# A two-layer graph attention kernel: a batch's exponentials in its own step, and one of four sums made by ACT

## The chip, the cores and the metric

The kernel runs on one core of a Trainium2 chip. The metric is the device time of one execution, in microseconds (us), as the median of several runs. The kernel before took 294.99 us (median of 3, 293.87 to 295.23). The engines are named PE (matrix multiplications and transposes), DVE (vector), ACT (activation functions), POOL (GpSimd) and SP (here a DMA queue).

## The reference

There are 16 batches of 512 nodes with 128 features, and a 512x512 matrix adj of small integers for each. Two layers follow each other, each with a normalisation ahead and the input added behind:

```
h = relu(layernorm(x)); hW = h @ W
f1 = hW @ a[:128]; f2 = hW @ a[128:]
e = leaky_relu(f1[:, :, None] + f2[:, None, :], 0.2)
logits = where(adj > 0, e, -9e15)
x = x + elu(softmax(logits, axis=1) @ hW)          # layer 0
h = relu(layernorm(x))
e_k = leaky((h * a_k) @ h.T)                        # k = 0..3, chosen where adj == k+1
x = x + sigmoid(chosen e, else -max) @ h + bias     # layer 1
```

The softmax of layer 0 runs over the first node index, so the kernel holds the logits transposed. adj of these inputs is 0 or 1, so layer 1 needs only e_0; the kernel checks that at run time, and a general path behind the flag does the rest. It isn't taken here.

## The kernel before

Nothing is scheduled by a planner: each engine has its own program, written out by hand, and they meet at semaphores. All of them walk through the same steps s = -1, 0, 1, ... 32. In step s, t = s is the batch in layer 0 and u = s - 16 the batch in layer 1; `has(t)` says whether that batch exists. What an engine does in a step, and in which order, is the list in its loop. An engine works its list strictly in order, so an instruction that waits holds up all behind it.

A batch in layer 0 passes through these stages. DVE makes mean and variance (`moments`, `merge`, L298, L309), POOL the reciprocal deviation (`deviation`, L199 to L204, in it the power L204) and the normalised rows xn (`normalise`, L216). PE transposes xn into the PSUM bank psT (`rows_to_columns`, L618), ACT applies Relu (`features`, L519: hT), PE multiplies with W and with the two columns for f1 and f2 (`features`, L634), DVE copies f1 and f2 to f_cols (L332). DVE makes the penalty from adj, pen, which is 0 or -2^55 (L321). POOL adds f1 to the penalty, four quarters of 512 columns (`arguments`, L228: arg). PE transposes arg, 4 tiles a quarter, into the banks 0 and 1 of PSUM in turn (`arguments`, L644). ACT makes Relu(4 (arg + f2)) to logit (`arguments`, L504), DVE adds that to arg and so gets -5 times the leaky result, and its minimum per row (`leaky`, L344: logit, neg_top); ACT makes the exponential and its sum (`exponentials`, L512; the sum is read out by a small instruction of the same line, into PSUM beside the features). DVE divides the features by the sums (`scale_h`, L336 and L339: hn), PE multiplies the weights with hn (`weigh`, L655, 8 matmul records a quarter), ACT and DVE make the elu and add it to rows (`outputs` L524, `add_relu` L349, `add_exp` L355).

Before the change the exponential of a batch's last quarter, scale_h and the last weigh quarter run in later steps: ACT makes `exponentials(t - 1, 3)` between the first two Relus of batch t, DVE makes `scale_h(t - 1)` behind `leaky(t, 0)`, and PE makes `weigh(t - 2, 3)` behind the first transposes.

The features of even batches stand in the banks 2 and 3, those of odd ones in 4 and 5. So `features(b)` of PE waits for `hn_sb` of batch b - 2, that is until scale_h has read the old ones. pen, arg, f_cols, hT, xn and prob are double buffers, logit and hn are single ones.

In layer 1, PE makes three products for each of four banks (`products`, L680) and adds the penalty there by a bf16 matmul (L663), ACT Relu (L542), DVE the leaky sum (`leaky_sum`, L380), ACT the sigmoid (`sigmoids`, L549), PE the weighing (`weigh1`, L695), DVE the result (L388). `high` (ACT, L530), `transposed_parts` (DVE, L365 and L368) and `high_low` (POOL, L237 and L239) split the transposed features in a high and a low part, two steps ahead. The next `rows_to_columns` writes psT again and waits for `h_low`, the end of transposed_parts. `relu_rows` (DVE, L375) makes h2, `rest` (POOL, L247) rows plus bias. `watch` (ACT, L535) looks for adj values above 1, twice a batch. PE's layer 1 begins when scale_h of the last batch is done.

Of the kernel before, what the change touches and what calls it, by code (L numbers as in the profile page):

```python
# [20 lines left out]
def build(nc, x, adj, W, a, a0, a1, a2, a3, bias, out):  # L21
# [14 lines left out]
    with ExitStack() as ctx:  # L36
# [78 lines left out]
        hT0, h_ps, f_sb, pen0, arg_sb = sems("hT0 h_ps f_sb pen0 arg_sb")  # L115
# [62 lines left out]
        def _(pool):  # L178
# [41 lines left out]
            def arguments(b):  # L220
# [6 lines left out]
                for c in range(C):  # L227
# [27 lines left out]
            for s in range(-1, 2 * B):  # L255
# [3 lines left out]
                if EARLY <= s + 3 < 2 * B:  # L259
                    deviation(s + 3)  # L260
                    if s + 4 < B:
                        load_adj(s + 4)
                    normalise(s + 3)
                if t == 0:
# [5 lines left out]
                if has(u + 2):  # L270
                    high_low(u + 2)
# [17 lines left out]
        def _(dve):  # L289
# [22 lines left out]
            def penalty(n):  # L312
# [3 lines left out]
                if 2 <= n < B + 2:  # L316
                    dve.wait_ge(arg_sb, n - 1)
                elif n >= B + 2:
                    dve.wait_ge(e_ps, 2 * (n - B - 1))
# [7 lines left out]
            def features(b):  # L327
                dve.wait_ge(h_ps, b + 1)
                if b >= 2:
                    dve.wait_ge(relu0, C * (b - 1))  # L330
                    dve.wait_ge(arg_sb, b - 1)
                nc.vector.tensor_copy(f_cols[:, b % 2, :, :], h_wide(b)[:, :, D:D + 2]).then_inc(f_sb, 1)  # L332
# [81 lines left out]
            for s in range(-1, 2 * B):  # L414
# [6 lines left out]
                if has(t - 1):  # L421
                    scale_h(t - 1)
                if has(t):
                    leaky(t, 1)
                if has(t - 2):
                    add_relu(t - 2)
                if has(t + 1):
                    features(t + 1)
                if has(u - 2):
                    result(u - 2)  # L430
                if has(u):
                    leaky_sum(u, 0)
                if has(t):
                    leaky(t, 2)
                if has(t - 2):
                    add_exp(t - 2)
                if n < 2 * B:
                    moments(n)
                if has(t):
                    leaky(t, 3)  # L440
                if n < 2 * B:
                    merge(n)
                if has(u):
                    leaky_sum(u, 1)
                if has(u + 2):
                    transposed_parts(u + 2)
                if s + 2 < 2 * B:
                    penalty(s + 2)
                if has(u + 2):
                    relu_rows(u + 2)  # L450
            result(B - 2)
# [45 lines left out]
        def _(act):  # L497
            def arguments(b, c):
# [3 lines left out]
                if b >= 1:  # L502
                    act.wait_ge(prob0, C * (b - 1) + c + 1)
                nc.scalar.activation(logit[:, c, :], ps[:, c % 2, :], ACT.Relu, bias=f_cols[:, b % 2, c, 1:2],  # L504
                                     scale=4.0).then_inc(relu0, 1)

# [53 lines left out]
            for s in range(-1, 2 * B):  # L560
# [3 lines left out]
                if has(t - 1):  # L564
                    exponentials(t - 1, 3)
                if has(t):
                    arguments(t, 1)
                    exponentials(t, 0)
                if has(t - 2) and t <= B:
                    outputs(t - 2)  # L570
                if has(t):
                    arguments(t, 2)
# [207 lines left out]
```

## Time and profile before

| what | value |
|---|---|
| median of 3 runs | 294.99 us |
| profiled execution | 293.41 us, its span 291.5 us |
| PE matmul, PE weight load | busy 254.9 us (87%), 222.0 us (76%) |
| DVE | busy 228.0 us (78%) |
| ACT | busy 210.3 us (72%) |
| POOL | busy 221.3 us (76%) |
| DMA | 17.32 MB, mean 59 GB/s |

The profile is that of one execution, 293.41 us long; its span of 291.5 us begins with the first recorded instruction. Times in its rows are us from the start of the span. Layer 0 fills the span from about 16 to 153 us and layer 1 the rest, with a few steps that hold both. All four engines are busy for most of the time, so their shares alone don't say which one bounds: that is to be read from one step of each layer. A line of the timeline gives start, duration, engine, line, operation and number of instructions, and in brackets how long the engine had been idle and what released it. A following instruction may start up to 0.1 us before the one ahead is listed as ended, so costs in a row of instructions are taken from start to start.

### The profile page before, as it was taken

The numbers are of one execution on the slowest core, as the hardware profiler recorded it, in microseconds if no ns is written. First come the engines' busy times: TensorE is split into PE (matmuls) and PEld (weight loads), VectorE is DVE, ScalarE is ACT, GpSimd is POOL, SyncE is SP. The second block draws the span as 40 slices with busy tenths as digits, with TensorE's granted clock in tenths as the row PEclk, the third lists the DMA queues.
The fourth block names the chain that finished last, engine by engine and source line by source line (L and its number), as shares of the span: only waits on it lengthen the run. The fifth ranks groups of instructions, "written<-read, shape, count | busy, mean of one in ns | idle before, by whom it ended". The sixth has DMA issues, their size and how long they took to land.

```text
span 291.5 us, 5993 instructions
## 1 busy us (share of the span) xinstructions
PE 254.9 (87%) x1989; PEld 222.0 (76%) x1989; DVE 228.0 (78%) x609; ACT 210.3 (72%) x371; POOL 221.3 (76%) x352
## 2 busy tenths in 40 slices
PE   1527999989999999999869999999999999999991
PEld 0426888878888888888767878888888888888891
DVE  2745678888889888888994779999999999977441
ACT  2106687777777887777764688888888888888870
POOL 5464789999999999978896639999999888885300
PEclk9999999999999999999997999999999999999999
DMA  5999543344444444310000001111111111100211
GB/s 141 234 235 250 98 60 47 53 66 71 72 74 73 72 76 64 52 30 0 4 0 2 0 2 36 39 37 38 36 39 36 36 38 37 34 23 20 72 38 39
DMA packets 26528, 17.32 MB, mean 59 GB/s; under 512 B 1664, under 2 KB 26496, under 8 KB 26496
## 3 DMA queue, kind: packets, MB, share of 16 engines
q0 software_dynamic: 8448, 8.39, 18.5%
q1 hardware_dynamic: 17616, 8.46, 10.3%
q8 instruction: 17, 0.28, 0.4%
q14 instruction: 15, 0.12, 0.2%
q10 hardware_dynamic: 432, 0.07, 0.1%
HBM read 21.11 MB, written 4.19 MB: 87 GB/s over the span
## 4 chain that ended last, share of the span: by engine, by line
PE 50%; POOL 18%; DVE 14%; issue 8%; ACT 6%; DMA 1%; DVEq 0%; ACTq 0%; POOLq 0%
PE ps L695 18%; PE ps L680 15%; POOL arg L228 12%; PE ps L663 5%; POOL xn L216 5%; PE ps L644 4%; DVE logit L344 4%; ACT logit L504 4%; PE ps L655 3%; DVE hn L339 3%; PE ps L618 2%; DVE stats L298 2%; PE ps L634 2%; DMA rows<-in_x_dram 1%; POOL rstd L204 1%
## 5 line engine op out<-in xcount | busy, mean ns | idle before, releaser
L504 ACT ACTIVATE logit<-ps,f_cols 128x512 f32<-128x512 f32 x64 | 43.9, 686 | 31.3 <-PE ps L644 30.6
L680 PE MATMUL ps<-h_parts,ah_parts 128*128 128x512 f32 x192 | 61.4, 429 | 2.9 <-DVE hn L339 2.4
L655 PE MATMUL ps<-hn,prob 128*128 128x128 f32 x512 | 62.1, 275 | 0.0
L228 POOL TENSOR_SCALAR arg<-pen,f_cols 128x512 f32<-128x512 bf16 x64 | 49.2, 784 | 16.1 <-DVE f_cols L332 8.4
L695 PE MATMUL ps<-h,prob 128*128 128x128 f32 x512 | 59.9, 275 | 0.0
L655 PEld LDWEIGHTS ps<-hn,prob 128*128 128x128 f32 x512 | 59.5, 192 | 0.0
L695 PEld LDWEIGHTS ps<-h,prob 128*128 128x128 f32 x512 | 58.4, 192 | 0.1
L344 DVE CUSTOM_DVE_ANT_0 logit<-ps,logit 128x512 f32<-128x512 f32 x64 | 43.6, 682 | 18.2 <-ACT logit L504 18.2
L644 PE MATMUL ps<-ident,arg 128*128 128x128 f32 x256 | 43.3, 297 | 15.3 <-POOL arg L228 10.2
L216 POOL TENSOR_SCALAR xn<-rows,less_mean,rstd 128x128 f32<-128x128 f32 x116 | 51.6, 455 | 2.6
L380 DVE TENSOR_TENSOR logit<-ps,logit 128x1024 f32<-128x1024 f32 x32 | 38.7, 1209 | 15.9 <-ACT logit L542 15.9
L644 PEld LDWEIGHTS ps<-ident,arg 128*128 128x128 f32 x256 | 31.2, 151 | 22.9 <-POOL arg L228 13.5
L512 ACT ACTIVATE prob<-logit,neg_top 128x512 f32<-128x512 f32 x64 | 46.0, 719 | 0.8 <-DVE neg_top L344 0.8
L542 ACT ACTIVATE logit<-ps 128x1024 f32<-128x1024 f32 x32 | 32.5, 1015 | 14.4 <-PE ps L663 14.4
L549 ACT ACTIVATE prob<-logit 128x1024 f32<-128x1024 f32 x32 | 33.6, 1059 | 7.0 <-DVE logit L380 7.0
L680 PEld LDWEIGHTS ps<-h_parts,ah_parts 128*128 128x128 f32 x192 | 32.1, 194 | 6.0 <-issue 2.6
L535 ACT ACTIVATE codes<-codes,minus_one 128x1024 bf16<-128x1024 bf16 x32 | 36.4, 1137 | 0.0
L204 POOL TENSOR_TENSOR rstd<-var_eps,minus_half 128x4 f32<-128x4 f32 x32 | 33.3, 1039 | 0.0
L298 DVE BATCH_NORM_STATS2 stats<-rows 128x6 f32<-128x128 f32 x128 | 27.6, 275 | 4.3 <-DMA rows<-in_x_dram 4.3
L663 PEld LDWEIGHTS ps<-ident_bf,pen 128*128 128x128 bf16 x256 | 14.7, 99 | 17.9 <-issue 17.9
L247 POOL TENSOR_TENSOR base<-rows,bias_less 128x512 f32<-128x512 f32 x16 | 23.1, 1446 | 4.3 <-DVE res L388 4.3
L239 POOL TENSOR_TENSOR ah_parts<-ahT,ah_parts 128x512 fp32r<-128x512 f32 x16 | 25.1, 1569 | 1.4
(54 smaller groups left out, 336.2 us busy)
## 6 DMA issues: line engine op xcount, KB each, us to landing
codes<-in_adj_dram POOLq DMA_DIRECT2D x16, 512.0 KB, 5.8
rows<-in_x_dram SPq DMA_DIRECT2D x16, 256.0 KB, 5.5
out_dram<-res SPq DMA_DIRECT2D x16, 256.0 KB, 2.2
W_ext<-in_L_gnn_W_dram ACTq DMA_DIRECT2D x1, 64.0 KB, 2.7
gate<-in_L_gnn_a_dram SPq DMA_DIRECT2D x4, 0.5 KB, 5.9
bias_rows<-in_L_gnn_bias_dram SPq DMA_DIRECT2D x1, 64.0 KB, 6.4
a_cols<-in_L_gnn_a_dram ACTq DMA_DIRECT2D x2, 0.5 KB, 3.5
```

What stands on the lines that cost most here:

```text
L204: nc.gpsimd.tensor_tensor(rstd[:, q, :], var_eps[:, q, :], minus_half[:, :], ALU.pow).then_inc(rstd_sb, 1)
L216: last = nc.gpsimd.tensor_scalar(xn[:, q, c, :], rows[:, n % B, c, :], less_mean[:, q, c:c + 1], rstd[:, q, c:c + 1], ALU.add, ALU.mult)
L228: last = nc.gpsimd.tensor_scalar(arg[:, q, c, :], pen[:, q, c, :], f_cols[:, q, c, 0:1], 1.0, ALU.add, ALU.mult)
L344: nc.vector.tensor_tensor_reduce(logit[:, c, :], ps[:, c % 2, :], logit[:, c, :], -SLOPE, 3.0e38, ALU.add, ALU.min, neg_top[:, c:c + 1]).t ...
L380: nc.vector.tensor_tensor(logit[:, two, :], ps[:, two, :], logit[:, two, :], ALU.add).then_inc(leaky1, 1)
L504: nc.scalar.activation(logit[:, c, :], ps[:, c % 2, :], ACT.Relu, bias=f_cols[:, b % 2, c, 1:2], scale=4.0).then_inc(relu0, 1)
L512: nc.scalar.activation(prob[:, b % 2, c, :], logit[:, c, :], ACT.Exp, bias=neg_top[:, c:c + 1], scale=-1.0, accum_out=totals(b)[:, c:c + 1 ...
L535: nc.scalar.activation(codes[:, b, two, :], codes[:, b, two, :], ACT.Relu, bias=minus_one[:, 0:1], accum_out=excess[:, 2 * b + half:2 * b ...
L644: last = nc.tensor.transpose(ps[:, c % 2, ci * P:(ci + 1) * P], arg[:, b % 2, ci, c * P:(c + 1) * P], ident[:, :])
L655: last = nc.tensor.matmul(psO[:, ci * D:(ci + 1) * D], prob[:, b % 2, c, ci * P:(ci + 1) * P], hn[:, c, :], start=(c == ci == 0), stop=(c ...
L680: nc.tensor.matmul(ps[:, c, :], ah_parts[:, q, left, c * P:(c + 1) * P], h_parts[:, q, right, :], start=(left == right == 0), stop=False, ...
L695: last = nc.tensor.matmul(out1(b)[:, ci * D:(ci + 1) * D], prob[:, b % 2, c, ci * P:(ci + 1) * P], h2[:, b % 4, c, :], start=(c == ci == 0 ...
```

## The change

It has these parts.

- **Sum.** POOL's `arguments` makes three quarters (`range(C - 1)`); the fourth is `last_sum` on ACT, an Identity activation with f1 as bias, with its own semaphore arg3_sb. PE's first transposes, and DVE's penalty and f_cols, wait for that semaphore too.
- **ACT in layer 0.** The order of a step is: Relus 0 and 1, outputs(t-2), exponential 0, features(t+2), Relus 2 and 3, last_sum(t+1), exponentials 1, 2 and 3. Nothing of batch t is left for step t+1.
- **DVE.** leaky 0 and 1, features(t+1) (f_cols), add_relu(t-2), moments and merge, leaky 2, add_exp(t-2), leaky 3, penalty(t+2), and at the end of the step scale_h(t). In layer 1 both leaky sums stand first and transposed_parts last, behind relu_rows.
- **PE.** transposes 0 and 1, features(t+1), rows_to_columns(t+2), transposes 2 and 3, then all four quarters of weigh(t-1). In step 16 the weighing of the last batch stands between and behind the two halves of products.
- **POOL.** Behind the sums: normalise(s+3) from a deviation made in the step before, the load of adj for batch s+5 (before: s+4), high_low, and deviation(s+4).
- **watch.** The second half of a batch is watched one step later, and both halves ahead of the sigmoids.

```diff
@@ POOL, arguments
-                for c in range(C):
+                for c in range(C - 1):
                     last = nc.gpsimd.tensor_scalar(arg[:, q, c, :], pen[:, q, c, :], f_cols[:, q, c, 0:1], 1.0,
...
@@ POOL, the loop
                 if EARLY <= s + 3 < 2 * B:
-                    deviation(s + 3)
-                    if s + 4 < B:
-                        load_adj(s + 4)
                     normalise(s + 3)
+                if s + 5 < B:
+                    load_adj(s + 5)
+                if has(u + 2):
+                    high_low(u + 2)
+                if s + 4 < 2 * B:
+                    deviation(s + 4)
...
@@ DVE, penalty and features
                     dve.wait_ge(arg_sb, n - 1)
+                    dve.wait_ge(arg3_sb, n - 1)
...
@@ DVE, the loop
-                if has(t - 1):
-                    scale_h(t - 1)
-                if has(t):
                     leaky(t, 1)
+                if has(t + 1):
+                    features(t + 1)
                 if has(t - 2):
                     add_relu(t - 2)
...
+                if has(u):
+                    leaky_sum(u, 0)
+                    leaky_sum(u, 1)
+                if n < 2 * B:
+                    moments(n)
+                    merge(n)
+                if has(t):
+                    leaky(t, 2)
+                if has(t - 2) and t < B:
+                    add_exp(t - 2)
+                if has(t):
+                    leaky(t, 3)
                 if has(u - 2):
                     result(u - 2)
...
                 if s + 2 < 2 * B:
                     penalty(s + 2)
                 if has(u + 2):
                     relu_rows(u + 2)
+                    transposed_parts(u + 2)
+                if has(t):
+                    scale_h(t)
@@ ACT
+            def last_sum(b):
+                act.wait_ge(pen0, b + 1)
+                act.wait_ge(f_sb, b + 1)
+                if b >= 2:
+                    act.wait_ge(s_ps, C * (b - 1))
+                nc.scalar.activation(arg[:, b % 2, C - 1, :], pen[:, b % 2, C - 1, :], ACT.Identity,
+                                     bias=f_cols[:, b % 2, C - 1, 0:1]).then_inc(arg3_sb, 1)
...
                 if has(t):
                     arguments(t, 0)
-                if has(t - 1):
-                    exponentials(t - 1, 3)
-                if has(t):
                     arguments(t, 1)
-                    exponentials(t, 0)
                 if has(t - 2) and t <= B:
                     outputs(t - 2)
                 if has(t):
-                    arguments(t, 2)
-                    exponentials(t, 1)
+                    exponentials(t, 0)
                 if has(t + 2):
                     features(t + 2)
                 if has(t):
+                    arguments(t, 2)
                     arguments(t, 3)
-                    exponentials(t, 2)
+                if has(t + 1):
+                    last_sum(t + 1)
+                if has(t):
+                    exponentials(t, 1)
...
+                if has(t):
+                    exponentials(t, 2)
+                    exponentials(t, 3)
+                if has(u - 1):
+                    watch(u - 1, 1)
+                if has(u) and u < B - 1:
+                    watch(u, 0)
                 if has(u):
                     sigmoids(u, 0)
                     sigmoids(u, 1)
-                    watch(u, 1)
@@ PE, arguments
                     pe.wait_ge(arg_sb, b + 1)
+                    pe.wait_ge(arg3_sb, b + 1)
@@ PE, the loop
                     arguments(t, 0)
-                if has(t - 2):
-                    weigh(t - 2, 3)
-                if has(t):
                     arguments(t, 1)
-                if has(t):
-                    arguments(t, 2)
                 if has(t + 1):
                     features(t + 1)
-                if has(t):
+                if s + 2 < 2 * B and s <= B:
+                    rows_to_columns(s + 2)
+                if has(t):
+                    arguments(t, 2)
                     arguments(t, 3)
                 if has(u):
                     products(u, 0)
-                    products(u, 1)
-                if s + 2 < 2 * B:
-                    rows_to_columns(s + 2)
                 if has(t - 1):
                     weigh(t - 1, 0)
-                if has(t - 1):
                     weigh(t - 1, 1)
+                if has(u):
+                    products(u, 1)
                 if has(t - 1):
                     weigh(t - 1, 2)
+                    weigh(t - 1, 3)
+                if s + 2 < 2 * B and s > B:
+                    rows_to_columns(s + 2)
```

## Rows read from the trace of the kernel before

**Rows 1.** Page, part 4: engines' shares of the chain that ended last.
```profile
PE 50%; POOL 18%; DVE 14%; issue 8%; ACT 6%; DMA 1%; DVEq 0%; ACTq 0%; POOLq 0%
```

**Rows 2.** Timeline, PE in one step of layer 0: start, duration, engine, line, operation.
```profile
86.03 0.66 PE L644 MATMUL ps<-ident,arg 128*128 128x128 f32 x4 [0.21 <-POOL arg L228]
...
89.17 1.13 PE L634 MATMUL ps<-W_ext,hT 128*128 128x130 f32 x8 [0.31 <-DVE hn L339]
...
90.14 0.60 PE L644 MATMUL ps<-ident,arg 128*128 128x128 f32 x4
...
90.57 0.60 PE L618 MATMUL ps<-ident,xn 128*128 128x128 f32 x4
...
91.01 2.84 PE L655 MATMUL ps<-hn,prob 128*128 128x128 f32 x24
...
94.06 0.42 PEld L644 LDWEIGHTS ps<-ident,arg 128*128 128x128 f32 x4 [0.40 <-POOL arg L228]
```

**Rows 3.** Timeline, ACT in the same step.
```profile
86.72 0.69 ACT L504 ACTIVATE logit<-ps,f_cols 128x512 f32<-128x512 f32 x1 [1.70 <-PE ps L644]
...
87.31 0.71 ACT L512 ACTIVATE prob<-logit,neg_top 128x512 f32<-128x512 f32 x1
...
87.92 0.16 ACT L512 ACTIVATION_READ_ACCUMULATOR prob<-logit,neg_top 128x1 f32 x1
...
88.64 0.71 ACT L512 ACTIVATE prob<-logit,neg_top 128x512 f32<-128x512 f32 x1
...
89.30 0.62 ACT L524 ACTIVATE oexp<-ps 128x512 f32<-128x512 f32 x1
...
89.82 0.68 ACT L504 ACTIVATE logit<-ps,f_cols 128x512 f32<-128x512 f32 x1
```

**Rows 4.** Timeline, DVE in the same step.
```profile
88.33 0.69 DVE L339 TENSOR_TENSOR hn<-ps,inv_total 128x512 f32<-128x512 f32 x1
...
89.96 0.69 DVE L349 SCALAR_TENSOR_TENSOR rows<-ps,rows 128x512 f32<-128x512 f32 x1 [0.33 <-ACT oexp L524]
...
90.57 0.15 DVE L332 COPY f_cols<-ps 128x8 f32<-128x8 f32 x1
...
93.70 0.85 DVE L321 TENSOR_SCALAR pen<-codes 128x2048 bf16<-128x2048 bf16 x1
```

**Rows 5.** Timeline, POOL in the same step.
```profile
88.69 1.74 POOL L216 TENSOR_SCALAR xn<-rows,less_mean,rstd 128x128 f32<-128x128 f32 x4
...
90.88 3.12 POOL L228 TENSOR_SCALAR arg<-pen,f_cols 128x512 f32<-128x512 bf16 x4 [0.45 <-issue]
```

**Rows 6.** Line L228, POOL's sums: duration in ns, least/median/most.
```profile
L228 POOL TENSOR_SCALAR arg<-pen,f_cols x64: 687/690/1129, 16.7 to 141.5; 128x512 f32<-128x512 bf16 x64
```

**Rows 7.** Timeline, transposes of arg in the opening.
```profile
31.13 1.11 PE L644 MATMUL ps<-ident,arg 128*128 128x128 f32 x4 [0.71 <-DVE neg_top L344]
```

**Rows 8.** Chain that ended last, in order of time: one weighing of 32 matmuls.
```profile
183.93 3.57 PE ps L695 x32
```

**Rows 9.** Windows: stretch, length, busy of PE, PEld, DVE, ACT, POOL; granted clock; DMA.
```profile
52.00:60.00 8.00, 7.29 (x63) 6.66 (x62) 6.72 (x23) 6.26 (x15) 7.32 (x13) 1.00 0.41 65
...
154.50:156.00 1.50, 1.50 (x6) 0.88 (x5) 0.00 (x0) 0.00 (x0) 1.33 (x4) 0.50 0.00 0
186.00:194.00 8.00, 8.00 (x67) 6.75 (x66) 7.87 (x19) 7.12 (x11) 7.32 (x11) 1.00 0.19 55
```

**Rows 10.** Timeline, the first products of layer 1.
```profile
153.34 0.93 PE L680 MATMUL ps<-h_parts,ah_parts 128*128 128x512 f32 x3 [2.43 <-DVE hn L339]
```

**Rows 11.** Groups of instructions by line: busy us, mean ns, idle before.
```profile
L535 ACT ACTIVATE codes<-codes,minus_one 128x1024 bf16<-128x1024 bf16 x32 | 36.4, 1137 | 0.0
...
L375 DVE TENSOR_SCALAR h<-xn 128x512 f32<-128x512 f32 x16 | 22.0, 1374 | 0.0
...
L365 DVE TENSOR_SCALAR ahT<-ps,gate 128x512 f32<-128x512 f32 x16 | 11.8, 739 | 0.0
...
L368 DVE SCALAR_TENSOR_TENSOR h_parts<-ps,h_parts 128x512 fp32r<-128x512 f32 x16 | 10.9, 680 | 0.0
```

More of the change, by code:

```diff
@@ L114, in build @@
         bn, mv, lm, ve, rstd_sb, xn_sb, xT = sems("bn mv lm ve rstd_sb xn_sb xT")
-        hT0, h_ps, f_sb, pen0, arg_sb = sems("hT0 h_ps f_sb pen0 arg_sb")
+        hT0, h_ps, f_sb, pen0, arg_sb, arg3_sb = sems("hT0 h_ps f_sb pen0 arg_sb arg3_sb")
         s_ps, relu0, leaky0, prob0, inv_sb, hn_sb, o_ps0, elu_exp, elu_sum, rows0 = sems(
@@ L269, in _ @@
                     pool.wait_ge(bias_sb, 2)
-                if has(u + 2):
-                    high_low(u + 2)
                 if has(u):
@@ L331, in features @@
                     dve.wait_ge(arg_sb, b - 1)
+                    dve.wait_ge(arg3_sb, b - 1)
                 nc.vector.tensor_copy(f_cols[:, b % 2, :, :], h_wide(b)[:, :, D:D + 2]).then_inc(f_sb, 1)
@@ L420, in _ @@
                     leaky(t, 0)
-                if has(t - 1):
-                    scale_h(t - 1)
-                if has(t):
                     leaky(t, 1)
+                if has(t + 1):
+                    features(t + 1)
                 if has(t - 2):
                     add_relu(t - 2)
-                if has(t + 1):
-                    features(t + 1)
+                if has(t - 2) and t >= B:
+                    add_exp(t - 2)
[8 more added lines that the diff above has]
+                if has(t - 2) and t < B:
+                    add_exp(t - 2)
+                if has(t):
+                    leaky(t, 3)
                 if has(u - 2):
                     result(u - 2)
-                if has(u):
-                    leaky_sum(u, 0)
-                if has(t):
-                    leaky(t, 2)
-                if has(t - 2):
-                    add_exp(t - 2)
-                if n < 2 * B:
-                    moments(n)
-                if has(t):
[L440 to L446, printed above, removed]
                 if s + 2 < 2 * B:
@@ L576, in _ @@
                 if has(t):
+                    arguments(t, 2)
                     arguments(t, 3)
-                    exponentials(t, 2)
+                if has(t + 1):
+                    last_sum(t + 1)
+                if has(t):
+                    exponentials(t, 1)
                 if has(u):
                     products(u, 0)
-                    watch(u, 0)
                     products(u, 1)
@@ L584, in _ @@
                     act.wait_ge(bias_sb, 1)
+                if u == 0:
+                    outputs(B - 1)
                 if has(u + 2):
                     high(u + 2)
-                if t == B:
-                    outputs(B - 1)
+                if has(t):
[5 more added lines that the diff above has]
+                    watch(u, 0)
                 if has(u):
@@ L591, in _ @@
                     sigmoids(u, 1)
-                    watch(u, 1)
+            watch(B - 1, 0)
+            watch(B - 1, 1)
             act.wait_ge(flag_sb, 1)
@@ L704, in _ @@
                     arguments(t, 0)
-                if has(t - 2):
-                    weigh(t - 2, 3)
-                if has(t):
                     arguments(t, 1)
+                if has(t + 1):
+                    features(t + 1)
+                if s + 2 < 2 * B and s <= B:
+                    rows_to_columns(s + 2)
                 if has(t):
                     arguments(t, 2)
-                if has(t + 1):
-                    features(t + 1)
-                if has(t):
                     arguments(t, 3)
```

## The prediction

> **What bounds the kernel now.** I read the page first. The chain that ended last is half PE, with POOL 18% and DVE 14% behind it [rows 1]. A kernel of two layers can have two bounds, so the windows and the timeline came next. In layer 1 PE is busy for 8.00 of 8.00 us (186 to 194), with DVE at 7.87 [rows 9]. The change takes no matmul away, so layer 1 can't get faster. Layer 0 is another matter. Its step repeats every 8.03 us (transposes at 86.03 and again at 94.06 [rows 2]), and PE sits idle in it before the features (0.31, released by hn) and before the first transposes (0.21, released by POOL's arg) [rows 2].
>
> Two things have nearly the same length there. The first is POOL's queue: xn 88.69 to 90.43, arg 90.88 to 94.00, then the statistics and the load up to the next xn, with only 0.45 us idle in a step [rows 5], so 7.58 us of work. The second is a lap through all engines: last arg ends 94.00, PE's transposes 94.06, ACT's Relu 0.69 later, then on ACT the exponential left over from the batch before (87.31, its sum read by 88.08), DVE's hn 88.33 to 89.02, PE's features 89.17, DVE's f_cols 90.57, POOL's arg 90.88 [rows 2 to 5]. The lap closes at 8.03. It is what the reader must see: the batch before stands in the middle of the lap of this batch, and four sums on POOL (3.12 us) stand in it too.
>
> **What is removed, added and moved.** (1) POOL makes three sums. One costs 0.69 (median), and one in four up to 1.13 [rows 6]; spaced as they are I take 0.67 off, which leaves POOL 6.9 us a step. (2) ACT gets that sum, a 128x512 operation with a column as bias, like its Relu. The Relu's start-to-start is 0.59 (86.72 to 87.31 [rows 3]); no row shows this sum with bf16 input, so the bounds are 0.52 (outputs, 89.30 to 89.82 [rows 3]) and 0.69 (the whole Relu), and I take 0.59, as the form is nearest. (3) All four exponentials, and scale_h, go into the batch's own step. The features of t+1 now wait for hn of t-1, which came a step earlier, and f_cols no longer waits for the exponential: the old lap is cut. In its place comes one through hn(t), which the features of t+2 need in the next step, because they write the banks it reads.
>
> I work the new step from the moment F at which PE starts the features of t+1. PE [rows 2, 8]: features 0.97, transposed rows 0.44, third and fourth transposes of arg 0.43 and 0.44, weighing 32 matmuls in 3.57, so arg of the next batch starts at F+5.85 and PE needs 5.85 + 0.88 = 6.7 in all. ACT [rows 3]: the third Relu can start at F+1.41+0.70 = F+2.11 (0.70 from transposes to Relu). Behind it stand two Relu-like operations more, the fourth Relu and the new sum: 3 x 0.59 = 1.77 in all, then two exponentials at 0.66 (88.64 to 89.30) and the last to the end of its read, 0.77 (87.31 to 88.08). That is F+5.97. DVE [rows 4]: hn starts 0.25 after that end, lasts 0.69, and features start 0.15 after it: F+7.06. That is one lap. The other goes through the first Relu of t+1, at F+5.85+0.70 = F+6.55, and from first to third Relu ACT has 0.59 + 0.59 + outputs 0.52 + exponential 0.66 + hT 0.52 (as outputs) = 2.88. With a step T the third Relu is then at 9.43 - T behind F, and 4.95 later F comes again: T = 14.38 - T, T = 7.19. The queues' own work is below this: PE 6.7, ACT 4 x 0.59 + 0.59 + 4 x 0.68 + 1.04 = 6.7, POOL 6.9. DVE has the same instructions as before, and 6.72 busy in 8 us [rows 9].
>
> The covers. The new wait on arg3_sb in front of PE's first transposes has the weighing ahead of it, and the sum is ready near F+4.1 against F+5.85: 1.7 us of cover. The same wait on DVE (penalty) comes at F+5.0: 0.9. POOL's sums start at F+1.6 and end at F+3.7: 2.1 of cover. The load of adj is issued a step earlier, and nothing here waits for it. DVE: between f_cols and the penalty stand the same operations as between 89.96 and 93.70 [rows 4], in another order, so the penalty starts at F+5.0, takes 0.85, ends at F+5.9, and scale_h can't start before F+6.0. That cover is only 0.1 us. It is the weakest place of the sum, because everything by which DVE gets late there lengthens the lap one for one.
>
> That leads to the port. The longest arg takes 1.13 where the median is 0.69 [rows 6], and the four of a step take 3.12 where four medians are 2.76 [rows 5]. The Trainium skill (SBUF — State Buffer, "SBUF: two separate sides") says that the shared pair of ports is an exclusive lock: a DVE operation in a two-port mode, or with two SBUF inputs against a reading GpSimd operation, and a GpSimd operation block each other for the whole instruction. The stretched sum agrees with that in kind. By that rule moving add_exp and the penalty beside other POOL work may cost or save up to 0.4 a step, and it is the mechanism of the first rival below.
>
> Opening. PE runs slowly there: four transposes take 1.11 at 31.13 against 0.60 to 0.66 later [rows 2, 7]. I stepped batches 0 to 2 through with doubled PE times. The first transposes start 0.7 earlier (one sum fewer), but the weighing of batch 0 now stands ahead of batch 2's transposes and partly at the slow pace. I get hn of batch 2 at 46.35 against 48.2 (88.33 less five steps): 1.8 gained, uncertain by 1.5 each way.
>
> Middle. From hn of batch 2 to that of 13 are 11 steps: 11 x (8.03 - 7.19) = 9.2 gained.
>
> Closing. In steps 14 and 15 DVE has transposed_parts (0.74 and 0.68) and relu_rows (1.37 on average) [rows 11] ahead of scale_h now, and in step 15 the transposes wait for leaky behind it. Stepped, the products of layer 1 start 17.6 after hn of batch 13 starts. Before it is 16.8 (88.33 + 48.2 = 136.5, to 153.34 [rows 10]): 0.8 lost. PE idles there for some 2 us as before (2.43 at 153.34 [rows 10]). The granted clock fell to 0.50, the 1.2 GHz level, behind that idle time, in 154.5 to 156 [rows 9]; I leave that drop in.
>
> Layer 1. PE's queue is unchanged in a steady step. Of the first two steps, transposed_parts stands last on DVE, and the transposes of rows behind it wait some 0.5 to 0.9; DVE then catches up: 0.9 lost. At the very end watch(14, 1), 1.14 us [rows 11], stands on ACT ahead of both sigmoids of batch 15, which the last weighing waits for, where before both watches had gone while PE worked: 0.7 lost.
>
> Sum: 1.8 + 9.2 - 0.8 - 0.9 - 0.7 = 8.6 gained. The profiled execution took 293.41 (span 291.5 and 1.9 around it), so it would take 284.8. The median of the three runs is 294.99, 1.6 above the profiled one, and I carry the difference: 286.4.
>
> **The rivals.** The first is that DVE comes late to scale_h. Its cover is 0.1 us, and penalty, add_exp and two leaky reductions stand ahead. If add_exp and penalty meet POOL once more (each up to 0.4, the excess of the long arg [rows 6]), hn is late by 0.3 to 0.5 and T is 7.5 to 7.7: 11 to 13 steps of 0.35 give 4 to 5 us back, so 291. For it: POOL is busy for nearly the whole step. Against it: what POOL does at that time is short xn pieces.
>
> The second is that the step stays where it is, because POOL's queue bounds after all: three sums, each stretched to 1.1 beside other DVE work, are 3.3, what four take now, and with its f_cols wait POOL closes at 7.9 to 8.0. Then the time is 294 to 295. Against it: of 64 sums most are at 0.69.
>
> The third is slower. In layer 1 DVE is busy for 7.87 of 8.00 [rows 9]. Each step's transposes of rows wait for transposed_parts of the step before, now the last thing in DVE's queue, behind the penalty and relu_rows. As long as DVE's step is shorter than PE's 7.91 that is harmless. Were relu_rows and the penalty to meet POOL's long two-input operations so that DVE's step is 8.8 (0.9 over), PE would wait each time, 12 to 14 steps of 0.9 would be 11 to 12, and the time 298. It decides from 7.91. Against it: the operations are the same and collide already.
>
> That the change doesn't do what it says would be that the sum on ACT pays nothing. It stands in the lap itself with 0.59: without it (all four on POOL) the lap formula gives 6.9, but POOL's 7.58 bounds, so I expect the hand-over to be worth 0.4 a step, 5 us, and the order alone the other 4.
>
> **How the numbers follow.** Forecast (T 7.0 to 7.4) 0.66; DVE late 0.20; step unchanged 0.08; slower 0.06. The forecast alone spans 283 to 289: T from 7.0 to 7.4 is 2 us each way, opening and joints another 1.5. For 8 in 10 I reach to 282 and to 292 in the DVE case. What a measurement can tell here from no change is about 0.5%, 1.5 us. Faster by more 0.86 (the first two), within it 0.08, slower 0.06.
>
> **What would show it.** In the new trace hn should repeat every 7.2 us; PE's features should wait for hn by up to 0.5 us, and nothing should wait for arg. ACT should go from the third Relu to the last exponential without a gap. If instead DVE has no idle time and hn starts late behind the penalty, it is the first rival; if PE waits for arg from POOL, the second; if in layer 1 PE waits before the transposes of rows, the third. The prediction is wrong in its core if the features don't wait for hn.

## The result

The changed kernel takes 280.94 us (median of 4 runs, 279.34 to 281.73) against 294.43 in the same comparison (4 runs, 293.53 to 295.23). The ratio is 0.9536, 95% interval 0.9479 to 0.9592. The forecast was 286.4 with a range from 282 to 292: the direction was right, the gain was 13.5 us where 8.0 to 8.6 was forecast, and the time lies 1.1 below the range. The profiled execution took 281.49, so it is 11.9 faster than the profiled one of before.

The page of the changed kernel, part 4 first: shares of the chain that ended last, and the granted clock in 40 slices of the span.

```profile
span 279.7 us, 6026 instructions
...
PEclk9999599999999999999999999999999999999998
...
PE 53%; ACT 22%; DVE 11%; issue 7%; POOL 2%; DMA 1%; ACTq 0%; DVEq 0%; POOLq 0%
```

POOL had 18% of the chain [rows 1] and has 2%, ACT had 6% and has 22%. That is the lap that the forecast put in place of the old one. The clock row shows something new, a fall in the fifth slice, in the opening.

A step of layer 0, PE first, as in [rows 2]: start, duration, engine, line, operation.

```profile
89.51 1.13 PE L649 MATMUL ps<-W_ext,hT 128*128 128x130 f32 x8 [0.27 <-DVE hn L342]
...
90.48 0.60 PE L633 MATMUL ps<-ident,xn 128*128 128x128 f32 x4
...
90.91 1.04 PE L660 MATMUL ps<-ident,arg 128*128 128x128 f32 x8
...
91.79 3.74 PE L671 MATMUL ps<-hn,prob 128*128 128x128 f32 x32
...
95.36 1.04 PE L660 MATMUL ps<-ident,arg 128*128 128x128 f32 x8
...
96.64 1.13 PE L649 MATMUL ps<-W_ext,hT 128*128 128x130 f32 x8 [0.24 <-DVE hn L342]
```

The features are 7.13 us apart. PE waits for hn there and nowhere else; the wait for arg is gone. The third transposes come 1.40 and the next batch's first ones 5.85 behind F, where 1.41 and 5.85 were worked out. Now ACT in the same step, which answers to [rows 3].

```profile
91.14 0.64 ACT L528 ACTIVATE hT<-ps 128x512 f32<-128x512 f32 x1
...
91.66 1.27 ACT L505 ACTIVATE logit<-ps,f_cols 128x512 f32<-128x512 f32 x2
...
92.79 0.75 ACT L513 ACTIVATE arg<-pen,f_cols 128x512 f32<-128x512 bf16 x1
...
93.41 0.74 ACT L521 ACTIVATE prob<-logit,neg_top 128x512 f32<-128x512 f32 x1
...
94.76 0.73 ACT L521 ACTIVATE prob<-logit,neg_top 128x512 f32<-128x512 f32 x1
...
95.39 0.16 ACT L521 ACTIVATION_READ_ACCUMULATOR prob<-logit,neg_top 128x1 f32 x1
...
96.00 1.26 ACT L505 ACTIVATE logit<-ps,f_cols 128x512 f32<-128x512 f32 x2 [0.45 <-PE ps L660]
...
98.81 1.28 ACT L505 ACTIVATE logit<-ps,f_cols 128x512 f32<-128x512 f32 x2
```

The new sum takes 0.62 from start to start (0.59 was taken), and ACT works from one first Relu to the last exponential without a gap; it waits once in a step, for PE's transposes. The pair of laps can be added up from these rows: features to the next batch's transposes 5.85, to the first Relu 0.64, from there to the third Relu 2.81 (96.00 to 98.81), from a third Relu to the next features 4.98 (91.66 to 96.64). That is 14.28 in two steps, 7.14 each; forecast were 5.85, 0.70, 2.88 and 4.95. DVE and POOL, answering to [rows 4, 5]:

```profile
94.65 0.76 DVE L323 TENSOR_SCALAR pen<-codes 128x2048 bf16<-128x2048 bf16 x1
...
95.58 0.18 DVE L339 RECIPROCAL inv_total<-ps 128x4 f32<-128x4 f32 x1 [0.17 <-ACT prob L521]
...
95.80 0.69 DVE L342 TENSOR_TENSOR hn<-ps,inv_total 128x512 f32<-128x512 f32 x1
...
91.12 2.03 POOL L228 TENSOR_SCALAR arg<-pen,f_cols 128x512 f32<-128x512 bf16 x3 [0.22 <-issue]
...
93.14 2.58 POOL L216 TENSOR_SCALAR xn<-rows,less_mean,rstd 128x128 f32<-128x128 f32 x4
```

DVE's cover ahead of scale_h is real and small, 0.17 (0.1 was forecast). On POOL the long instructions are other ones now: the sums take 2.03 for three, their median, and xn takes 2.58 where it took 1.74 [rows 5], with the penalty down to 0.76 from 0.85. Two of the four pieces of xn take 0.87 and not 0.44, one beside add_exp on DVE and one beside the penalty. That is 0.84 us a step on xn, where I had put 0.4 on such a meeting. It is no loss for POOL as a whole: the sums lost 1.09 where 0.67 was taken, the first operation of the deviation went from 0.51 to 0.19, and POOL's work is 7.14 - 0.22 = 6.92 a step, where 6.9 was forecast. That the number came out is luck, since two shifts that were not forecast cancel. The shift agrees with the port of which the prediction spoke, but no run isolates it.

Now the gain by parts of the execution. The marks that divide it: hn of batches 2 and 13, the first products of batches 0 and 3 of layer 1, the last result. In the kernel before:

```profile
48.16 0.69 DVE L339 TENSOR_TENSOR hn<-ps,inv_total 128x512 f32<-128x512 f32 x1
...
136.53 0.69 DVE L339 TENSOR_TENSOR hn<-ps,inv_total 128x512 f32<-128x512 f32 x1
...
179.35 0.94 PE L680 MATMUL ps<-h_parts,ah_parts 128*128 128x512 f32 x3
...
285.48 0.69 DVE L388 TENSOR_TENSOR res<-ps,base 128x512 f32<-128x512 f32 x1 [3.07 <-PE ps L695]
```

And in the changed one:

```profile
45.81 0.69 DVE L342 TENSOR_TENSOR hn<-ps,inv_total 128x512 f32<-128x512 f32 x1
...
124.38 0.69 DVE L342 TENSOR_TENSOR hn<-ps,inv_total 128x512 f32<-128x512 f32 x1
...
141.61 0.93 PE L696 MATMUL ps<-h_parts,ah_parts 128*128 128x512 f32 x3 [0.19 <-DVE hn L342]
...
166.56 0.94 PE L696 MATMUL ps<-h_parts,ah_parts 128*128 128x512 f32 x3
...
273.29 0.69 DVE L391 TENSOR_TENSOR res<-ps,base 128x512 f32<-128x512 f32 x1 [3.67 <-PE ps L711]
```

| part (gain in us, a loss is negative) | forecast | profiles | worked out |
|---|---|---|---|
| opening, to hn of batch 2 | 1.8 | 2.35 | 48.16 - 45.81 |
| middle, 11 steps | 9.2 | 9.80 | 88.37 - 78.57 |
| closing, to the first products | -0.8 | -0.42 | 16.81 - 17.23 |
| join, from the first products to those of batch 3 | -0.9 | +1.06 | 26.01 - 24.95 |
| layer 1, to the last result | -0.7 | -0.60 | 106.13 - 106.73 |
| behind it | 0 | -0.4 | |
| span | 8.6 | 11.8 | 291.5 - 279.7 |

### The profile page after: what moved, and what is told of

Its sections match the earlier page's. It is cut to its first block, busy times and chain, and to the rows that moved or that the text cites. A ratio compares the mean times of both kernels' runs of the same rounds, so it can differ in the third digit from the quotient of the medians.

```text
span 279.7 us, 6026 instructions
## 1 busy us (share of the span) xinstructions
PE 248.3 (89%) x1989; PEld 221.4 (79%) x1989; DVE 214.2 (77%) x609; ACT 218.6 (78%) x387; POOL 208.9 (75%) x336
## 4 chain that ended last, share of the span: by engine, by line
PE 53%; ACT 22%; DVE 11%; issue 7%; POOL 2%; DMA 1%; ACTq 0%; DVEq 0%; POOLq 0%
PE ps L711 21%; PE ps L696 16%; ACT prob L521 9%; ACT logit L505 7%; PE ps L679 5%; PE ps L671 4%; DVE hn L342 4%; PE ps L633 3%; PE ps L660 3%; ACT arg L513 2%; PE ps L649 2%; ACT hT L528 2%; DVE stats L299 1%; DMA rows<-in_x_dram 1%; POOL rstd L204 1%
## 5 line engine op out<-in xcount | busy, mean ns | idle before, releaser
L216 POOL TENSOR_SCALAR xn<-rows,less_mean,rstd 128x128 f32<-128x128 f32 x116 | 67.2, 591 | 0.2
L383 DVE TENSOR_TENSOR logit<-ps,logit 128x1024 f32<-128x1024 f32 x32 | 39.1, 1224 | 28.6 <-ACT logit L551 28.6
L671 PE MATMUL ps<-hn,prob 128*128 128x128 f32 x512 | 60.8, 277 | 0.0
L696 PE MATMUL ps<-h_parts,ah_parts 128*128 128x512 f32 x192 | 60.1, 421 | 0.2 <-DVE hn L342 0.2
L505 ACT ACTIVATE logit<-ps,f_cols 128x512 f32<-128x512 f32 x64 | 41.0, 692 | 10.6 <-PE ps L660 10.5
L347 DVE CUSTOM_DVE_ANT_0 logit<-ps,logit 128x512 f32<-128x512 f32 x64 | 42.4, 679 | 7.7 <-ACT logit L505 7.6
L660 PE MATMUL ps<-ident,arg 128*128 128x128 f32 x256 | 36.0, 287 | 7.7 <-POOL arg L228 5.6
L228 POOL TENSOR_SCALAR arg<-pen,f_cols 128x512 f32<-128x512 bf16 x48 | 32.8, 696 | 13.0 <-issue 7.9
L558 ACT ACTIVATE prob<-logit 128x1024 f32<-128x1024 f32 x32 | 32.0, 1051 | 0.0
L237 POOL CAST ah_parts<-ahT 128x512 fp32r<-128x512 f32 x16 | 9.8, 610 | 24.5 <-DVE ahT L368 24.5
L247 POOL TENSOR_TENSOR base<-rows,bias_less 128x512 f32<-128x512 f32 x16 | 20.5, 1279 | 9.4 <-DVE res L391 9.4
```

The lines of the kernel that those rows point to most:

```text
L216: last = nc.gpsimd.tensor_scalar(xn[:, q, c, :], rows[:, n % B, c, :], less_mean[:, q, c:c + 1], rstd[:, q, c:c + 1], ALU.add, ALU.mult)
L228: last = nc.gpsimd.tensor_scalar(arg[:, q, c, :], pen[:, q, c, :], f_cols[:, q, c, 0:1], 1.0, ALU.add, ALU.mult)
L347: nc.vector.tensor_tensor_reduce(logit[:, c, :], ps[:, c % 2, :], logit[:, c, :], -SLOPE, 3.0e38, ALU.add, ALU.min, neg_top[:, c:c + 1]).t ...
L383: nc.vector.tensor_tensor(logit[:, two, :], ps[:, two, :], logit[:, two, :], ALU.add).then_inc(leaky1, 1)
L660: last = nc.tensor.transpose(ps[:, c % 2, ci * P:(ci + 1) * P], arg[:, b % 2, ci, c * P:(c + 1) * P], ident[:, :])
L671: last = nc.tensor.matmul(psO[:, ci * D:(ci + 1) * D], prob[:, b % 2, c, ci * P:(ci + 1) * P], hn[:, c, :], start=(c == ci == 0), stop=(c ...
```

## The experiments

The theory after the result: the middle is right, two laps over POOL's queue; the miss is in the opening and at the join, and it is the clock of PE and the size of the waits there.

**The order alone.** POOL makes all four sums, ACT none.

```diff
-                for c in range(C - 1):
+                for c in range(C):
...
-                if has(t + 1):
-                    last_sum(t + 1)
```

> The new order alone: POOL makes all four sums again, ACT none, arg3_sb and its waits are gone. Theory (two laps and POOL's queue under them): the laps alone would give 6.9 us a step, but POOL's queue in the changed kernel is 7.14 less 0.22 idle, 6.92 of work, and a fourth sum of 0.67 makes it 7.6. So hn should repeat every 7.6 us, POOL should stand without idle time, and the time is 281 + 13 x 0.46 = 287. Rival (POOL has room, the laps bound): hn every 6.9 us and 278, so that the sum on ACT costs time.

Measured: 285.14 us, ratio 0.9689 (0.9664 to 0.9714). From batch 4 on hn repeats every 7.68. POOL's timeline:

```profile
92.99 3.63 POOL L228 TENSOR_SCALAR arg<-pen,f_cols 128x512 f32<-128x512 bf16 x4
96.61 1.73 POOL L216 TENSOR_SCALAR xn<-rows,less_mean,rstd 128x128 f32<-128x128 f32 x4
98.29 0.82 POOL L192 DMA_DIRECT2D codes<-in_adj_dram  x1
99.19 0.19 POOL L199 TENSOR_SCALAR var_eps<-mean_var 128x4 f32<-128x4 f32 x1
99.47 0.20 POOL L201 TENSOR_SCALAR less_mean<-mean_var 128x4 f32<-128x4 f32 x1
99.62 1.03 POOL L204 TENSOR_TENSOR rstd<-var_eps,minus_half 128x4 f32<-128x4 f32 x1
100.67 3.64 POOL L228 TENSOR_SCALAR arg<-pen,f_cols 128x512 f32<-128x512 bf16 x4
```

No bracket stands on any line: POOL never waits, and its queue is the step, 7.68 where 7.6 was expected. The rival falls. The time is 2 us less than expected: hn of batch 2 comes at 43.45, 4.7 ahead of the kernel before, so the opening, where POOL doesn't bound yet, kept its gain. This profiled execution had no fall of the clock there (it had one at 136 to 142). And with four sums on POOL it is the sums that are long, 3.63, and xn has its 1.73 again.

**The sum alone**, in the old order.

```diff
-                for c in range(C):
+                for c in range(C - 1):
...
                     exponentials(t, 2)
+                if has(t + 1):
+                    last_sum(t + 1)
```

> The sum alone: the kernel before in its old order, with the fourth sum on ACT behind exponential 2 of the step. Theory: the old lap contains four sums of POOL, and now three; it falls from 8.03 by 0.45 to 0.67, to 7.4 to 7.6 us a step, the time is 294.4 - 13 x 0.5 = 288. Rival (the features' wait for hn bounds the old order, the sums have cover): the step stays at 8.0 and the time at 294.

Measured: 290.24 us, 0.9851 (0.9829 to 0.9874); the step is 7.71. It fell by 0.32, less than the 0.45 to 0.67 that left the lap, and the gain is 4 us, not 6. This profiled execution had a fall of the clock in the opening (30 to 38), with hn of batch 2 at 49.56, 1.4 late. The timeline shows what is late next:

```profile
90.78 2.84 PE L668 MATMUL ps<-hn,prob 128*128 128x128 f32 x24
...
93.54 0.63 PE L657 MATMUL ps<-ident,arg 128*128 128x128 f32 x4
```

The next batch's first transposes (93.54) have no wait any more; PE comes to them only when it is through with 24 matmuls of weighing. With steps of 8.03, 7.68, 7.71 and 7.14 the sum is worth 0.32 in the old order and 0.54 in the new one, the order 0.35 with four sums on POOL and 0.57 with three. Each takes away a bound that hides the other's gain.

**The sum twice.** A second one writes a spare tensor; DVE's penalty and f_cols wait for it as they do for the first.

```diff
+                act.wait_ge(again, b)
+                nc.scalar.activation(spare[:, :], pen[:, b % 2, C - 1, :], ACT.Identity,
+                                     bias=f_cols[:, b % 2, C - 1, 0:1]).then_inc(again, 1)
```

> The changed kernel with the sum made twice on ACT, the second time into a spare tensor, so that 0.6 us more stand between the fourth Relu and the last three exponentials. Theory (two laps in alternation, T is half of their sum): the step grows by half of it, 0.3, from 7.14 to 7.44, and the time by 13 x 0.3 = 4 to 285. Rival (one lap through hn and the features): the step grows by the whole 0.6 to 7.75 and the time is 289. Second rival (ACT has idle time to take it): no change.

Measured: 287.77 us, 0.9783 (0.9763 to 0.9803), step 7.68. The step grew by 0.54, nearly the whole sum, as the rival said. But the rival isn't right alone, since a single lap of 7.06 doesn't give 7.14. The prediction has both numbers: one lap is 7.06, half of the two-lap sum is 7.19, and the step is the larger one. Add 0.61 to the leg that both contain, and they are 7.67 and 7.49; now the first is larger, and measured is 7.68. My expectation had carried on with the second alone. PE's and ACT's lines show the change of bound:

```profile
92.62 1.13 PE L655 MATMUL ps<-W_ext,hT 128*128 128x130 f32 x8 [0.79 <-DVE hn L345]
...
94.22 0.60 ACT L534 ACTIVATE hT<-ps 128x512 f32<-128x512 f32 x1 [0.33 <-PE ps L639]
```

ACT now waits inside the step for PE's transposed rows, which it did not before, and no longer ahead of the first Relu. So the single lap runs by way of the transposed rows and hT, and not by the third transposes of arg, as the prediction has it; both come to the same length, the third Relu 2.10 behind the features here and 2.11 there.

**DVE late by a known amount.** Two statistics operations into a spare tensor, between leaky 3 and the penalty.

```diff
+                    dve.wait_ge(again, t)
+                    for k in range(2):
+                        last = nc.vector.bn_stats(spare[:, k, :], rows[:, t, k, :])
+                    last.then_inc(again, 1)
```

> The changed kernel with two statistics operations more on DVE, 0.20 us each from start to start, into a spare tensor, between leaky 3 and the penalty. Theory (the lap goes through scale_h, and DVE's cover ahead of it is the 0.18 us that it is seen idle there): the step grows by 0.40 - 0.18 = 0.2, to 7.35, and the time by 13 x 0.2 = 2.7 to 283.6. Rival (the alternation of two laps leaves more room): no change, 281.

Measured: 283.94 us, 0.9635 (0.9588 to 0.9682). The time is what was expected, and for the wrong reason. hn repeats in 7.18 and 7.26 by turns, 7.22 on average, so the steps explain 11 x 0.08 = 0.9 us. hn of batches 14 and 15 came 0.8 later, counted from batch 13, with no idle time on DVE ahead of either. And this profiled execution had two falls of the clock, one at the join:

```profile
28.90:32.10 3.20, 3.20 (x17) 3.20 (x17) 1.82 (x11) 1.57 (x4) 2.29 (x5) 0.50 1.14 185
141.60:144.80 3.20, 3.20 (x15) 2.06 (x15) 0.63 (x1) 0.02 (x1) 2.98 (x6) 0.51 0.02 5
```

(Windows: stretch, length, busy of PE, PEld, DVE, ACT, POOL, then the granted clock.) The fall at the join costs 1.6 in this order too: from the first products to those of batch 3 it is 26.53, and 24.95 in the changed kernel. The one in the opening is shorter than that of the changed kernel's profile (28 to 35), and hn of batch 2 comes at 43.60, 2.2 earlier. So the place ahead of scale_h is as narrow as forecast. The reciprocal starts 0.16 and 0.22 behind the end of ACT's last read, where it was 0.03, so hn is 0.16 late on average, and 0.08 of it reaches the step. That is what a pair of laps gives, in which a delay in the one leg counts half; the single lap gives 7.06 + 0.16 = 7.22 as well, so this run can't tell them apart.

**PE kept busy at the join**, in the kernel before: 20 transposes of the identity (FILL), without a use.

```diff
                         pe.wait_ge(leaky0, C * B)
+                        for k in range(FILL):
+                            nc.tensor.transpose(ps[:, 0, (k % C) * P:(k % C + 1) * P], ident[:, :], ident[:, :])
                         pe.wait_ge(hn_sb, B)
```

> The kernel before with 20 idle transposes of the identity ahead of PE's wait for hn of the last batch, some 2.2 us of work in the 2.43 us in which PE is idle before layer 1. They change no result. Theory (the fall of the granted clock at 154 us comes from that idle time): the clock stays at 2.4 GHz over 154 to 158, the first products take 0.94 us and not 1.5 to 1.6, and the profiled span is 1.5 us shorter than that of the kernel before, 290. Rival (the fall is a matter of the moment): 0.50 at the join again, and the same span.

Measured: 292.57 us, 0.9926 (0.9899 to 0.9953). In the medians that is 1.9 less, and the interval leaves out no change. But the profiled execution was the slowest of the four, its span of 291.8 no shorter than before. Windows of the opening and the join:

```profile
31.00:37.60 6.60, 6.16 (x28) 5.93 (x29) 3.56 (x14) 4.30 (x11) 5.16 (x10) 0.50 0.59 82
154.50:158.00 3.50, 3.18 (x24) 2.11 (x22) 0.99 (x2) 0.82 (x1) 3.13 (x6) 1.00 0.00 0
```

The join ran at the full 2.4 GHz and took 7.93 from the first products to the next, where before took 9.50: a fall there costs 1.6 us. But this execution had its fall in the opening, at the 1.2 GHz level over 6.6 us, and its hn of batch 2 came at 49.72 and not 48.16, 1.6 later. And that the filling prevented the fall at the join isn't shown, for the sum alone had PE idle even longer there, without filling, and no fall in its window either:

```profile
151.40 0.93 PE L693 MATMUL ps<-h_parts,ah_parts 128*128 128x512 f32 x3 [2.66 <-DVE hn L341]
...
151.40:159.30 7.90, 7.90 (x64) 6.64 (x65) 4.96 (x13) 3.55 (x5) 3.28 (x8) 1.00 0.01 2
```

So the same idle time is followed by a fall in one execution and not in another. The medians fit the theory that the filling removes falls at the join, and the profile can't show it. What was safe to say ahead is only that a fall may cost 1.6 at either place.

**PE kept busy in the opening**, in the changed kernel.

```diff
+            def fill(count):
+                for k in range(count):
+                    nc.tensor.transpose(psO[:, (k % C) * P:(k % C + 1) * P], ident[:, :], ident[:, :])
...
+                if s == 0:
+                    fill(24)
+                if s == 1:
+                    fill(8)
                 if has(t):
                     arguments(t, 0)
                     arguments(t, 1)
+                if s == 1:
+                    fill(10)
```

> The changed kernel with transposes of the identity, without a use, in PE's idle time of the opening: 24 ahead of batch 0's first transposes, 8 ahead of batch 1's, 10 ahead of the features of batch 2. Theory (the opening is long because PE works at half pace there, and the fall of the granted clock, 28.5 to 35.4 us in the profiled execution, costs about what separates its hn of batch 2, 45.8, from the 43.4 of the execution with four sums on POOL that had no such fall): the clock stays up from before 20 us on, hn of batch 2 comes at 42 to 43.5, the step stays at 7.14, the time is 278 to 279. Rival (the opening is bound by ACT and DVE, the pace of PE has cover): hn of batch 2 at 45.8 and 281.

Measured: 277.23 us, 0.9443 (0.9408 to 0.9478); hn of batch 2 at 41.42, the step 7.14. The transposes of batch 0 now run at twice the pace:

```profile
13.85 4.06 PE L718 MATMUL ps<-ident 128*128 128x128 f32 x24
19.67 1.09 PE L660 MATMUL ps<-ident,arg 128*128 128x128 f32 x8 [1.76 <-POOL arg L228]
```

The second row is those of batch 0; they took 1.97 in the changed kernel. The theory stands in the direction: hn of batch 2 comes 4.4 us earlier than in the changed kernel's profiled execution. The slow pace alone is about 1.5 of it. An execution with the changed kernel's opening and no fall of the clock has hn of batch 2 at 42.88 (the join, below), so the fall is the other 2.9.

**The same in the kernel before**, 24 and 16 transposes.

> The kernel before with transposes of the identity, without a use, in PE's idle time of the opening: 24 ahead of batch 0's first transposes and 16 ahead of batch 1's. Theory (the slow pace of PE in the opening is common to both orders, but the new one has more of it in its laps: with a fall of the clock there it lost 2.9 us by hn of batch 2, the old one 1.6): the kernel before gains less than the 3.7 us that the same filling gave the changed kernel, about 2: 292.5. Rival (the opening was equally exposed): 3.7 less, 290.5.

Measured: 292.58 us against 295.04 in its comparison, 0.9921 (0.9891 to 0.9950). The amount fits. That the new order gains more isn't shown: the ratio of this kernel fell by 0.008, that of the changed one by 0.009 (0.9536 to 0.9443), and the intervals are wider than the difference. Nor does filling always keep the clock up: this profiled execution had two falls, one in the filled opening, and hn of batch 2 still came at 46.45, 1.7 earlier than before.

```profile
22.70:25.90 3.20, 3.20 (x17) 3.20 (x17) 0.87 (x4) 1.90 (x5) 0.20 (x1) 0.52 0.70 192
152.40:155.60 3.20, 3.20 (x14) 2.06 (x14) 0.00 (x0) 0.14 (x1) 2.92 (x8) 0.51 0.00 0
```

**The end.** watch(14, 1) behind the last sigmoids.

```diff
-                if has(u - 1):
+                if has(u - 1) and u < B - 1:
                     watch(u - 1, 1)
...
+            watch(B - 2, 1)
             watch(B - 1, 0)
```

> The changed kernel with watch(14, 1) behind the sigmoids of batch 15 and not ahead of them. Theory: the last weighing waited 0.55 us for those sigmoids, and nothing else is late there, so that wait goes: 280.4. Rival (another wait takes its place): 280.9. The difference is less than one comparison can tell, the profile must show it: PE's last weighing back to back with the one before.

Measured: 279.44 us, 0.9494 (0.9465 to 0.9523). The times can't tell it from the changed kernel, the lines can. The changed kernel, then this one:

```profile
269.44 3.81 PE L711 MATMUL ps<-h,prob 128*128 128x128 f32 x32 [0.55 <-issue]
```

```profile
265.15 7.48 PE L712 MATMUL ps<-h,prob 128*128 128x128 f32 x64
```

The wait of 0.55 is gone, and the last two weighings are one row of 64.

**The join.** scale_h of batch 15 first, PE's rows behind the first products, watch(0, 0) between the Relus.

```diff
+                if t == B - 1:
+                    scale_h(t)
                 if has(u + 2):
                     relu_rows(u + 2)
                     transposed_parts(u + 2)
-                if has(t):
+                if has(t) and t < B - 1:
                     scale_h(t)
...
                     products(u, 0)
+                    if u == 0:
+                        watch(0, 0)
                     products(u, 1)
...
-                if s + 2 < 2 * B and s <= B:
+                if s + 2 < 2 * B and s < B:
                     rows_to_columns(s + 2)
...
                     products(u, 0)
+                if s == B:
+                    rows_to_columns(s + 2)
```

> The changed kernel with three edits where layer 0 ends: scale_h of batch 15 ahead of relu_rows and transposed_parts, PE's transposes of rows of step 16 behind the first products, and watch(0, 0) between the two Relus of batch 16's step, where ACT is idle. Theory (my two mis-sized terms are waits at the join): products start 1.2 us earlier after hn of batch 14, the wait of 1.0 us ahead of the first weighing of layer 1 goes, in all 2 us, 279. Rival: transposed_parts, now behind scale_h, comes late for the second products, and half is given back: 280.

Measured: 278.20 us, 0.9481 (0.9441 to 0.9522). From hn of batch 13 to the first products it is 15.97 (17.23), from there to those of batch 3 24.21 (24.95): 2.0 in all, as expected. By luck its profiled execution had no fall in the opening, whose code is that of the changed kernel, so the two show what one costs. The windows of 28.6 to 35.2, the changed kernel first:

```profile
28.60:35.20 6.60, 5.53 (x26) 5.56 (x27) 4.26 (x18) 4.06 (x8) 4.00 (x8) 0.50 1.09 222
```

```profile
28.60:35.20 6.60, 5.76 (x52) 5.80 (x53) 5.18 (x19) 5.84 (x13) 5.52 (x10) 1.00 0.98 200
...
42.88 0.69 DVE L342 TENSOR_TENSOR hn<-ps,inv_total 128x512 f32<-128x512 f32 x1
```

In the same time PE got through 52 instructions, not 26, and hn of batch 2 came at 42.88, not 45.81. This fall in the opening costs the new order 2.9 us, the one in the old order cost 1.6. The shorter one of the execution with DVE late (28.9 to 32.1) left hn of batch 2 at 43.60, so it cost 0.7.

**All three together:** PE busy in the opening, the end and the join, as above.

> The edits of the three kernels before this one together. If they add: 280.9 less 2.3, 0.5 and 2.0, so 276. If the first products start earlier only to meet a late wait behind them, 278.

Measured: 274.03 us (273.49 to 274.99), 0.9324 (0.9296 to 0.9352), 7% below the kernel before and the best of this study. It is 2 better than expected, and the profile shows where: hn of batch 2 comes at 41.20, 4.6 before that of the changed kernel, where I had reckoned with 2.3 for the opening. But 2.9 of the 4.6 is the fall that the changed kernel's profiled execution had; against the execution of the join, which had none, the filling is worth 1.7. The five runs lie within 1.5 us and all show a clock of 0.995.

## Why the prediction was right, and where it failed

**Right.** The bounds of layer 0 (a queue of POOL of nearly the length of a lap), the new lap with its leg through hn and the features, and its length: 7.19 forecast, 7.14 measured. The covers in a steady step: nothing waits for arg3_sb, PE waits 0.24 to 0.27 for hn, DVE is idle 0.17 ahead of scale_h. In the opening the first isn't so: PE waits 1.43 for ACT's sum of batch 1 (at 26.67). The new sum at 0.59 is 0.62. That the hand-over is worth something only because POOL's queue would bound (7.58 forecast, 7.68 measured), shown by the order alone, though the split is other than I said: the sum on top of the order gives 4.2 us in the medians, the order by itself 9.4. By the same marks in its profile, 4.7 of that is the opening and 4.6 the middle; closing, join and layer 1 (-0.5, 1.1, -0.6) nearly cancel. The wait in front of the last weighing was 0.55 where 0.7 was taken. None of the rivals came. But the reason that I gave against the first, that POOL only has short xn pieces then, was wrong: it is those pieces that doubled, and the sums that got shorter.

**Failed: "I leave that drop in".** The closing term took the fall of the granted clock at 154 us [rows 9] as part of the kernel. It belongs to an execution and not to the kernel: the kernel before with the filled opening had it again, the sum alone did not, behind a wait of the same length. In the profiled execution of the changed kernel the join ran at full clock. That is 1.6 of the 2.0 us by which the term for layer 1's first steps was off, the largest error in the table: 0.9 lost was forecast and 1.06 gained was measured. A fall at the join cost 1.6 in both orders (9.50 against 7.93, 26.53 against 24.95). The remaining 0.4 are its waits: 1.0 ahead of the first weighing and 0.2 ahead of the rows, where before had 0.5, so the loss is 0.5 without the clock and not 0.9. The fall that the changed kernel had in its opening worked the other way: the term for the opening (1.8) comes out at 2.35 with it and at 48.16 - 42.88 = 5.3 without. The bound of 1.5 that I put on it was too small on the side of the gain.

**Failed: "I carry the difference".** The profiled execution of before lay 1.0 below the median of the comparison, that of after 0.55 above it, so the medians are 13.5 apart and the profiles 11.9. To carry 1.6 over from before to after, where after had -0.55, was worth 2.1 us of the error of 5.5. The other 3.3 is the table's.

**Mis-sized.** The middle by 0.6 (0.05 a step), the closing by 0.4 (17.23 against 17.6). Each of these is small, and all lean to one side, together with the clock. In the step it is ACT's costs: 0.64 and 2.81 where 0.70 and 2.88 were taken. The range was made from the uncertainty of the step, which was the best known of all terms, and had too little for the two places that I had stepped.

**Open.** What decides whether the clock falls in the opening, at the join or not at all. Of the twelve profiled executions seven had a fall in the opening and three at the join, two of these had both, one had it just ahead of the join and three had it nowhere in layer 0 or at the join. The changed kernel and the one with the new join have the same opening, and only the first had a fall there.

## What to carry to other kernels

When several engines are nearly full, work out all laps and all queues, keep the list, and take the largest each time something is added: a change of 0.6 in one leg moved the bound from the pair of laps to the single one. Two changes that each free one bound can be worth more together than the sum of both (0.89 a step against 0.35 and 0.32 here). And what the clock did in one profiled execution is a property of that execution: take it out of the sum on both sides and put it in the range.

## What the runs showed of the hardware

The pace of PE in the opening can be bought with work that has no use: with 24 transposes from 13.9 us on, the transposes of batch 0 took 1.09 and not 1.97 in the changed kernel, and by the ratios 2.3 us were gained in the kernel before and 2.7 in the changed one. Whether it also narrows the spread isn't shown. The changed kernel's four spans are 277.6 to 279.8 us, and with PE busy early the five of the last kernel are 271.6 to 272.9; but the ten of the kernel before with the filling are 289.1 to 292.7, wider than the thirteen without it, 291.6 to 294.1.

POOL's short instructions took twice their time when another order put other DVE instructions beside them. In layer 0 (60 to 120 us) the pieces of xn have a median of 0.866 us in the changed kernel and of 0.442 in the kernel before, where none is over 0.445; with the same order and four sums on POOL xn is back at 1.73 for four, and the sums take 3.63. The Trainium skill (SBUF — State Buffer, "SBUF: two separate sides") has a lock on the shared pair of ports, held for a whole instruction. The doubled pieces agree with it in kind, but no run here isolates one.
